# A mixer kernel's last LSTM chunk in parts of two steps, with the quantised weights made before its first part and turned within its steps

**Trace summary.** One profiled execution on the slowest core, in us unless ns is written; L12 is line 12 of the kernel. 1 busy time (PEld: TensorE's weight loads), 2 busy tenths in 40 slices (PEclk: granted clock), 3 DMA queues, 4 the chain that ended last, 5 costly groups with the idle time before them and its releaser, 6 DMA issues.

```text
span 826.1 us, 12385 instructions
## 1 busy us (share of the span) xinstructions
PE 584.3 (71%) x3344; PEld 476.6 (58%) x3344; DVE 579.5 (70%) x1397; ACT 459.4 (56%) x1000; POOL 265.0 (32%) x269
## 2 busy tenths in 40 slices
PE   6559999999999987669700005675664879999860
PEld 6458987779877766457500003454443668777650
DVE  6789776757666745567989895887844767677762
ACT  4646665556554434448698647786332456566540
POOL 0777752000720017100000000221377730077274
PEclk9999999999999999879955556998775989999995
DMA  9939542112321012000000004000012222245351
GB/s 337 353 106 319 166 109 59 45 31 73 102 54 44 20 55 52 17 0 1 0 0 0 0 0 152 1 1 0 19 52 89 89 81 78 77 127 159 91 137 61
DMA packets 67249, 65.21 MB, mean 79 GB/s; under 512 B 8306, under 2 KB 56946, under 8 KB 67188
## 3 DMA queue, kind: packets, MB, share of 16 engines
q1 hardware_dynamic: 58996, 47.52, 18.5%
q0 software_dynamic: 8192, 16.92, 7.2%
HBM read 31.34 MB, written 33.07 MB: 78 GB/s over the span
## 4 chain that ended last, share of the span: by engine, by line
PE 43%; DVE 20%; ACT 14%; POOL 10%; issue 9%; DMA 4%; POOLq 0%; DVEq 0%; SPq 0%; ACTq 0%
PE bank L581 4%; POOL xrows L1993 4%; PE bank L560 3%; PE bank L569 3%; ACT gate_s L1085 3%; PE bank L875 3%; POOL hrow L1972 3%; ACT gate_s L1097 3%; PE bank L561 3%; PE bank L562 3%; PE bank L515 3%; PE bank L601 2%; POOL xrows L1958 2%; PE bank L516 2%; PE bank L517 2%
## 5 line engine op out<-in xcount | busy, mean ns | idle before, releaser
L1972 POOL DMA_INDIRECT hrow<-yrows,idx x64 | 61.1, 955 | 167.2 <-DMA yrows<-ysb 148.6
L2006 POOL DMA_INDIRECT hsrow<-yrows,idx x64 | 60.8, 950 | 85.9 <-DMA yrows<-ysb 66.6
L1958 POOL DMA_INDIRECT xrows<-hrow,idx x64 | 66.1, 1034 | 40.7 <-DVE idx L1336 21.5
L581 PE MATMUL bank<-wall,hT_hi 128*128 (+1 forms) x255 | 77.7, 339 | 1.1 <-DVE wall L1301 0.6
L2012 POOL TENSOR_TENSOR wall<-wall_raw,wall 128x512 fp32r<-128x512 f32 x8 | 10.0, 1274 | 211.2 <-ACT wall L1170 211.2
L1993 POOL DMA_INDIRECT xrows<-hsrow,idx x64 | 61.8, 965 | 47.7 <-DVE idx L1336 28.5
L875 PE MATMUL bank<-wall,hT_hi 128*128 x170 | 61.1, 360 | 13.3 <-DVE hT_lo L1879 9.0
L1455 DVE SCALAR_TENSOR_TENSOR h<-bank,xg,silu 128x352 f32<-128x352 f32 x85 | 49.5, 582 | 20.6 <-ACT silu L992 11.0
L690 PE MATMUL bank<-con,tiny 128*1 128x128 f32 x5 | 1.8, 352 | 86.5 <-DVE tiny L1613 86.5
L560 PE MATMUL bank<-wall,xg_hi 128*128 x170 | 59.4, 349 | 1.8 <-DVE xg_lo L1441 1.8
L992 ACT ACTIVATE silu<-bank,xg 128x352 f32<-128x352 f32 x85 | 47.3, 556 | 22.4 <-PE bank L562 21.8
(11 more groups left out here) (332 smaller groups left out, 1954.8 us busy)
## 6 DMA issues: line engine op xcount, KB each, us to landing
yrows<-ysb SPq DMA_DIRECT2D x170, 64.0 KB
xrows<-zeros SPq DMA_DIRECT2D x11, 792.0 KB, 9.1
xg<-xrows SPq DMA_DIRECT2D x19, 264.0 KB, 3.5
xg<-xrows SPq DMA_DIRECT2D x19, 256.0 KB, 2.9
wall_raw<-in_w_up SPq DMA_DIRECT2D x8, 352.0 KB, 11.0
tok<-in_x SPq DMA_DIRECT2D x4, 512.0 KB, 9.0
wall_raw<-in_w SPq DMA_DIRECT2D x2, 1024.0 KB, 6.6
out<-orow SPq DMA_DIRECT2D x8, 256.0 KB, 2.2
```

Of the source, the lines that this page charges most:

```text
L581: last = pe.matmul(y, hT_hi[0:rows, n % 2, at], weights(n, rows, DOWN0 + 2 * P * c, 2 * P), start=(c == 0), stop=(c == 2))
L1958: nc.gpsimd.indirect_dma_start(out=xrows[c], out_offset=bass.IndirectOffsetOnAxis(ap=idx[:, k, s:s + 1], axis=0), in_=hrow[:, s, :], in_of ...
L1972: nc.gpsimd.indirect_dma_start(out=yg[:, k, s - STEP0[c], :], out_offset=None, in_=yrows[c], in_offset=bass.IndirectOffsetOnAxis(ap=idx[:, ...
L2006: nc.gpsimd.indirect_dma_start(out=yg3[q % 4][:, k, j, :], out_offset=None, in_=yrows3[c], in_offset=bass.IndirectOffsetOnAxis(ap=idx[:, k ...
```

**Timings so far.**

| what | value |
| --- | --- |
| time, median of 3 runs | 828.65 us (828.17 to 831.1) |
| the profiled execution: time, span | 827.88 us, 826.1 us |
| PE, DVE, ACT, POOL busy, share of the span | 71%, 70%, 56%, 32% |
| 24 gathers of the last chunk on POOL | first 305.33 us, last 334.65 us |
| last expert tile's store on its way; load of the raw weights issued | 303.55 us; 303.92 us |
| PE keeping itself busy ahead of the first part (36 matmuls) | 304.25 to 312.69 us |
| granted clock of TensorE, 303 to 334 / 334 to 347 / 352 to 362 us | 1.00 / 0.74 / 0.85 |
| gate matmuls of step 24 / step 26 (eight records) | 1.16 us / 2.08 us |
| PE idle ahead of step 26's gate matmuls; ahead of step 29's | 5.31 us; 2.50 us |
| scales of the weights (reduce, scale, reciprocal) | 347.77 us: 1.34, 0.18, 0.38 us |
| rounding (multiply, round, multiply) | 1.35 us, 0.76 us, 1.35 us |
| splitting: ACT `l1_hi` x3; DVE `l1_lo` x3 | 1.22 us; 362.10 us, 1.48 us |
| maximum over all states starts | 363.49 us |

**Computes.**

```python
def _L1_cond_ref(x, h0, Wx, Wh, b):                 # LSTM, 32 steps
    xW = jnp.einsum('ntd,dk->tnk', x, Wx) + b
    def step(carry, xw_t):
        prev_h, prev_c = carry
        a = xw_t + prev_h @ Wh
        i = sigmoid(a[:, :H]); f = sigmoid(a[:, H:2*H]); o = sigmoid(a[:, 2*H:3*H]); g = tanh(a[:, 3*H:])
        next_c = f * prev_c + i * g
        next_h = o * jnp.tanh(next_c)
        return ((next_h, next_c), next_h)
    ...
def lpbq_dequant(w):                                # blocks of 32 weights
    wb = w.reshape(O, I // 32, 32)
    s = jnp.maximum(jnp.max(jnp.abs(wb), axis=-1, keepdims=True) / 7, 1e-12)
    return (jnp.clip(jnp.round(wb / s), -8, 7) * s).reshape(O, I)
def _L1_ffn_ref(x, w_gate, w_up, w_down):
    x = act_qdq(x)                                  # one scale: max|x| of the whole tensor
    up = act_qdq(x @ lpbq_dequant(w_up).T)
    gate = act_qdq(x @ lpbq_dequant(w_gate).T)
    ...
x = x + _L0_ffn_ref(_L0_cond_ref(x, ...), ...)      # mixture of 8 experts
x = x + _L1_ffn_ref(_L1_cond_ref(x, cond, ...), ...)
```

**Change tried.** The last chunk's parts become six of 2 steps each. VectorE makes the quantised weights right after it has fetched the cell state, ahead of the first part's `combine`. TensorE turns them in three groups of 4, 4 and 1 tiles, at the end of steps 22, 24 and 26, through one PSUM bank; ScalarE copies a group's high half at the end of the same step, and VectorE takes the low half at the end of the next. Two of the matmuls that keep TensorE busy (`keep_awake`) fall away in each of steps 22 to 27. In SBUF `sig_s`, whose space holds the raw and the rounded weights, changes places with `l1_hi` and `l1_lo`.

```diff
--- before.py
+++ after.py
@@ -41,7 +41,7 @@
 NSLOT = 4 * len(GROUPS)
 FIRST_TILE = [n for n, (c, t, g, j) in enumerate(TILES) if j == 0]
 CHUNK_TILE = [sum(NT[:c]) for c in range(CHUNKS + 1)]
-SPLIT = [[2, 2, 4], [2, 2, 4, 4], [2, 2, 2, 2, 4]]
+SPLIT = [[2, 2, 4], [2, 2, 4, 4], [2, 2, 2, 2, 2, 2]]
 PARTS = [(c, STEP0[c] + sum(SPLIT[c][:k]), n) for c in range(CHUNKS) for k, n in enumerate(SPLIT[c])]
 PART_OF = [p for p, (c, s0, n) in enumerate(PARTS) for _ in range(n)]
 SLOT_OF = {}
@@ -54,6 +54,7 @@
 COMBINE_AT = [(at - (2 if PARTS[p][2] == 4 and k == 0 else 1), p, k) for at, p in PART_AT.items() for k in range(2)]
 TAIL = [s for s in range(S) if s not in SLOT_OF]
 TAIL_PARTS = {s: p for p, (c, s, n) in enumerate(PARTS) if s not in SLOT_OF}
+TURN_L1 = [TAIL[0] + 2, TAIL[0] + 4, TAIL[0] + 6]
 SLOTS = max(NTT, max(STEP_AT)) + 2
 TURNED = []
 for _n in range(-2, SLOTS):
@@ -227,10 +228,10 @@
 
 
         layer1 = ExitStack()
-        (gate_s, sig_s, l1_hi, l1_lo) = [
+        (gate_s, l1_hi, l1_lo, sig_s) = [
             layer1.enter_context(nc.sbuf_tensor(n, s, d)) for n, s, d in [
-                ("gate_s", [P, NB * 3 * N], F32), ("sig_s", [P, 2, 3 * N], F32),
-                ("l1_hi", [P, 9, P], F32R), ("l1_lo", [P, 9, P], F32R)]]
+                ("gate_s", [P, NB * 3 * N], F32), ("l1_hi", [P, 9, P], F32R), ("l1_lo", [P, 9, P], F32R),
+                ("sig_s", [P, 2, 3 * N], F32)]]
 
 
         dmod, ysT, rhs_q, lsc = [
@@ -659,6 +660,14 @@
                     if g != 3:
                         m.then_inc(zt_mm, 1)
 
+            def turn_l1(b):
+
+                pe.wait_ge(l1q_done, 1)
+                need(pe, l1_lo_done, b)
+                for n in range(4 * b, min(4 * b + 4, 9)):
+                    last = pe.transpose(GV[3][:, n % 4 * P:(n % 4 + 1) * P], l1_q[:, n * P:(n + 1) * P], ident)
+                last.then_inc(l1T_mm, 1)
+
             pe.wait_ge(cell_done, TAIL[0] + 1)
             pe.transpose(XT[:, 0:P], cell[:], ident).then_inc(h_turned, 1)
             keep_awake(36)
@@ -670,15 +679,12 @@
                     turn_x1(TAIL_PARTS[s + 2])
                 if s % 2 == 1 and s < S - 1:
                     gate_inputs(s + 1)
-                if s < S - 1:
+                if s in TURN_L1:
+                    turn_l1(TURN_L1.index(s))
+                elif s - 1 not in TURN_L1 and s < S - 1:
+                    if s > TURN_L1[-1]:
+                        pe.wait_ge(l1_lo_done, 3)
                     keep_awake(2)
-                else:
-
-                    pe.wait_ge(l1q_done, 1)
-                    for n in range(9):
-                        last = pe.transpose(GV[n // 4][:, n % 4 * P:(n % 4 + 1) * P],
-                                            l1_q[:, n * P:(n + 1) * P], ident)
-                    last.then_inc(l1T_mm, 1)
 
             spread = [0]
 
@@ -1040,16 +1046,19 @@
                     nc.scalar.activation(gact[:, g, :], gate_at(s, g), ACT.Tanh, scale=0.5,
                                          bias=prm("blT")[:, g:g + 1]).then_inc(gate_done, 1)
 
+            def high_l1(b):
+                act.wait_ge(l1T_mm, b + 1)
+                nc.scalar.copy(l1_hi[:, 4 * b:min(4 * b + 4, 9), :].rearrange("p n d -> p (n d)"),
+                               GV[3][:, 0:min(4, 9 - 4 * b) * P]).then_inc(l1_hi_done, 1)
+
             high_x1(TAIL_PARTS[TAIL[0]])
             for s in TAIL:
                 gate_tanh(s)
                 cell_tanh(s)
                 if s + 2 in TAIL_PARTS:
                     high_x1(TAIL_PARTS[s + 2])
-            act.wait_ge(l1T_mm, 1)
-            for b in range(3):
-                nc.scalar.copy(l1_hi[:, 4 * b:min(4 * b + 4, 9), :].rearrange("p n d -> p (n d)"),
-                               GV[b][:, 0:min(4, 9 - 4 * b) * P]).then_inc(l1_hi_done, 1)
+                if s in TURN_L1:
+                    high_l1(TURN_L1.index(s))
 
 
             act.wait_ge(factor_done, 1)
@@ -1571,39 +1580,36 @@
                                       apply_absolute_value=True).then_inc(part_max, 1)
                 if s + 2 in TAIL_PARTS:
                     low_x1(TAIL_PARTS[s + 2])
+                if s - 1 in TURN_L1:
+                    low_l1(TURN_L1.index(s - 1))
+
+            def low_l1(b):
+                dve.wait_ge(l1_hi_done, b + 1)
+                at = slice(4 * b, min(4 * b + 4, 9))
+                dve.tensor_tensor(l1_lo[:, at, :].rearrange("p n d -> p (n d)"), GV[3][:, 0:min(4, 9 - 4 * b) * P],
+                                  l1_hi[:, at, :].rearrange("p n d -> p (n d)").bitcast(F32),
+                                  ALU.subtract).then_inc(l1_lo_done, 1)
 
             dve.wait_ge(h_turned, TAIL[0] + 1)
             link(dve, dve.tensor_copy(cell_t[:], XT[:, 0:P]))
-            combine(TAIL_PARTS[TAIL[0]], 0)
-            combine(TAIL_PARTS[TAIL[0]], 1)
-            low_x1(TAIL_PARTS[TAIL[0]])
-            for s in TAIL[:-BS]:
-                step_t(s)
-
             raw = l1_raw.rearrange("p (g k) -> p g k", k=32)
             qv = l1_q.rearrange("p (g k) -> p g k", k=32)
             dve.wait_ge(l1w_in, 16)
             link(dve, dve.tensor_reduce(wscale[:, 0, :], raw, X, ALU.max, apply_absolute_value=True))
             link(dve, dve.tensor_scalar(wscale[:, 0, :], wscale[:, 0, :], 1.0 / 7.0, TINY, ALU.mult, ALU.max))
             link(dve, dve.reciprocal(wscale[:, 1, :], wscale[:, 0, :]))
-            for j in range(BS):
-                step_t(TAIL[-BS + j])
-                if j == 0:
-                    link(dve, dve.tensor_tensor(qv, raw, wide(wscale[:, 1, :], 32), ALU.mult))
-                    link(dve, dve.tensor_scalar(l1_q, l1_q, MAGIC, MAGIC, ALU.add, ALU.subtract))
-                if j == 1:
-                    dve.tensor_tensor(qv, qv, wide(wscale[:, 0, :], 32), ALU.mult).then_inc(l1q_done, 1)
-                if j == 2:
+            link(dve, dve.tensor_tensor(qv, raw, wide(wscale[:, 1, :], 32), ALU.mult))
+            link(dve, dve.tensor_scalar(l1_q, l1_q, MAGIC, MAGIC, ALU.add, ALU.subtract))
+            dve.tensor_tensor(qv, qv, wide(wscale[:, 0, :], 32), ALU.mult).then_inc(l1q_done, 1)
+            combine(TAIL_PARTS[TAIL[0]], 0)
+            combine(TAIL_PARTS[TAIL[0]], 1)
+            low_x1(TAIL_PARTS[TAIL[0]])
+            for s in TAIL:
+                step_t(s)
+                if s == S - 2:
                     link(dve, dve.tensor_scalar(ysT[:], prm("condT"), P ** -0.5, None, ALU.mult))
                     link(dve, dve.tensor_tensor(f1[:, 0, :], ysT[:], ysT[:], ALU.mult))
                     link(dve, dve.tensor_tensor(f1[:, 1, :], prm("l2w"), prm("l2w"), ALU.mult))
-            for b in range(3):
-                dve.wait_ge(l1_hi_done, b + 1)
-                at = slice(4 * b, min(4 * b + 4, 9))
-                dve.tensor_tensor(l1_lo[:, at, :].rearrange("p n d -> p (n d)"), GV[b][:, 0:min(4, 9 - 4 * b) * P],
-                                  l1_hi[:, at, :].rearrange("p n d -> p (n d)").bitcast(F32),
-                                  ALU.subtract).then_inc(l1_lo_done, 1)
-
             counted = [0]
 
             def whole_max(columns_at):
```

**After the run.** Faster: a run takes 0.57% less time than it did.

The changed kernel took 824.78 us (median of 10 runs, 823.12 to 827.4), beside 829.58 us for the kernel before in the same comparison. The ratio is 0.9943, with a 95% interval of 0.9928 to 0.9957, so the gain is about 4.7 us (3.6 to 6.0 us). The profiled execution took 825.68 us with a span of 823.7 us. The forecast was 822.8 us, 819.8 to 826.2 us.

The account below looks back on a forecast made before the run. Bound by a serial loop, each LSTM step waiting for the last state. 8.8 + 1.4 - 1.8 - 1.9 - 0.6 = 5.9 us gained, so 822.8 us, range 819.8 to 826.2 us.

Parts of the forecast that it names:

- The main mechanism: Steps 25 to 31: the 5.03 us wait for the part of four, TensorE's lower clock after it, and scales and rounding go.
- The gain in the loop: Steps 25 to 31: seven steps at 3.03 us, 21.2 us in place of 30.02 us, a gain of 8.8 us.
- turning and splitting in five steps: Within the steps: VectorE and ScalarE lose an estimated 0.2 to 0.6 us in each of five steps, 1.9 us.
- The low halves behind the last state: After the last state: the low halves, 1.48 us before, leave the path, a gain of 1.4 us.
- The making of the weights ahead of the first part: Chunk start: weights land 4.0 us after issue, making ends near 313.4 us, first combine starts 1.8 us later.
- the loss at the start: Chunk start: 1.8 us for the later first combine and 0.6 us for slow first matmuls on TensorE.
- a slow start of TensorE: Ahead of the first part: TensorE idles 2 us and may run its first matmuls slowly, 0.6 us on average.
- The way to a slower kernel that the forecast named: Last twelve steps: TensorE stays at the lower clock, some 3.9 us a step, kernel 831 us; chance of slower by over 0.5% 0.04.

**Why the prediction was right, and which terms were off.**

The forecast was a gain of 5.9 us, and 4.7 us were measured (3.6 to 6.0 us). The main mechanism was right; at the start of the chunk, and in part of the loop, the right size came of other causes than the forecast named. What lies ahead of the chunk shifts between executions, so the profiles are compared by the time from the issue of the raw weights' load.

**The main cause** of the 4.7 us gain is that the last four steps' expert rows come in two parts of two. Before, step 25 waited 5.03 us for eight gathers at once, and TensorE came out of the wait at half clock (granted 0.50, which is 1.2 GHz; eight gate records took 2.08 us, not 1.16 us). With the parts of two alone, and the weights left in their old place, the kernel already reached a ratio of 0.9945 to before, and the whole change 0.9943. The weights' move alone gave 0.9976, about 2 us.

**The gain in the loop** was put at 8.8 us for seven steps at 3.03 us, from which 1.9 us of turning and splitting in five steps had to come off. Steps 25 to 31 fell from 30.02 to 22.05 us and steps 21 to 24 rose from 12.10 to 12.77 us. Against an even pace 0.67 us were lost in the first stretch and 22.05 - 21.2 = 0.85 us in the second, 1.5 us together, so the two terms taken together were right to some 0.4 us. That is in part luck. Read step by step, the splitting cost 0.67 us in step 24, 0.28 us in step 26 and some 0.2 us in step 28, about 1.2 us. Another 0.65 us is a second slow spell of TensorE in step 25 (granted clock 0.50 from 337 to 340 us), for which the forecast had no term.

**The low halves behind the last state** were to give 1.4 us; the maximum started 1.28 us nearer to that state.

**The making of the weights ahead of the first part** was to delay the first combine by 1.8 us, because the load lands late and 5.5 us of work follow. It was delayed by 1.80 us, and in the two profiles that have the making and full clock (the weights' move alone, and the change with 44 filling matmuls) the state of step 20 came 1.78 and 1.84 us later than before. But the wait that ended last there was another, so the agreement is in part luck. In these two, and before, the state of step 20 comes 2.36 or 2.37 us after the second part's combine starts; the path through the first combine ends 0.3 to 0.4 us earlier, by the idle time of ScalarE ahead of the state's `Tanh`. The second part's combine started 1.77 and 1.83 us later than before, because the last of its gathers was issued 1.76 and 1.78 us later: two gathers ahead of it took about twice as long beside VectorE's multiplications. The forecast had no such term. When the last two operations of the making were moved behind the first part, the first combine was back in its place and the second part's combine still came 1.95 us late, so nothing was won.

**The term that was mis-sized** is the loss at the start. The forecast allowed 2.4 us, 1.8 us for the making and 0.6 us for a slow start of TensorE; in the profiled execution it was 3.44 us. With this and the measured sizes of the other terms the sum is 8.8 + 1.28 - 1.5 - 3.44 = 5.14 us, where the forecast had 5.9 us. Of the 3.44 us, 2.80 us are the second part's combine: 1.74 us because its last gather was issued later, and 1.06 us more between that issue and the combine, whose cause stays open. From the load's issue the combine starts at 12.77 us before and at 15.57 us after; its line before and after:

```profile
316.69 1.26 DVE L1476 SCALAR_TENSOR_TENSOR tok<-hrow,cw,tok 128x128 f32<-128x128 f32 x4 [1.99 <-DMA hrow<-yrows,idx]
...
320.58 1.26 DVE L1485 SCALAR_TENSOR_TENSOR tok<-hrow,cw,tok 128x128 f32<-128x128 f32 x4 [3.12 <-DMA hrow<-yrows,idx]
```

TensorE stood at half clock from the first input matmuls on, and the state came 3.00 us after that combine and not 2.37 us, so the slow clock adds 0.63 us on top of the late data; had the data come as in the two profiles at full clock, it would, by estimate, have cost about 1.65 us (18.57 us against 16.91 and 16.97 us).

The reason given for the slow start, that TensorE idles 2 us ahead of the first part, was not borne out. A kernel with that same idle time, 2.13 us, kept full clock; and a kernel with only the parts changed, which idles 0.57 us there, fell to half clock in the middle of the same input matmuls. With 44 filling matmuls for 36 the profile had full clock, but the time was not apart from the change.

**What the forecast didn't see** is that the two halves of the change don't add up. In the profiles the parts alone bring the maximum 4.45 us earlier and the weights alone 2.58 us, which together is 7.03 us, and the change brought 5.14 us. Of the 1.89 us between them 0.39 us lie at the start and 1.50 us in steps 25 to 31. There the kernel with the weights alone got back 0.56 us of what it had lost, because step 25 still waited for its gathers (4.48 us). It got back no more, since the gathers that it waited for were late as well. The rest is not assigned to a cause: each of the three kernels has a slow spell of TensorE in these steps, and each at another place.

The way to a slower kernel that the forecast named, the lower clock through all twelve steps, came only in part: there were two spells, at the start and in step 25, and most steps between and behind them took 2.93 to 2.95 us.

**What to carry to other kernels.**

When a loop waits for a group of transfers, look at how many of them the wait covers: here one line that halved the last group, and by it also let each half be read later, brought nearly the whole gain. Work that is moved into an engine's idle time is free only as far as its inputs are there; here the load landed 4.07 us after its issue, into a gap that ended 3.7 us later, with 5.5 us of work behind it. A later wait absorbs a delay only as far as what it waits for isn't delayed too: with the weights moved alone, the wait in step 25 gave back 0.56 us of 2.38 us, because the same work had held up the gathers. And where two paths end close together, as at the start here, freeing one of them wins nothing: so changes are to be summed on the chain, not each by itself.

**What the runs showed of the hardware that was not expected.**

**The slow spell of TensorE's clock falls in different places with the same work ahead of it.** The kernel with only the parts changed does exactly what the kernel before does up to step 20's gate matmuls, with idle gaps of nearly the same length. Before, the twelve input matmuls ran at full clock; here the clock fell among them (each line is one matmul of 256 columns, in TensorE's timeline of that kernel):

```profile
315.61 0.28 PE L649 MATMUL bank<-xs_hi,wx_hi 128*128 128x256 f32 x1
...
315.96 0.41 PE L649 MATMUL bank<-xs_hi,wx_hi 128*128 128x256 f32 x1
...
317.24 1.91 PE L657 MATMUL bank<-xh,par 128*128 128x128 f32 x8
```

The windows of that kernel give a granted clock of 0.97 from 315 to 316 us and 0.50 from 316 to 319 us; its state of step 20 came 1.27 us later than before. One profile thus says little of what a short idle gap costs. The Trainium skill, "TensorE: Matmul & The Clock Gate", section "What's actually happening", says of a kernel's first matmuls that the point of change depends on the phase at which they meet the gate, and that it differs between runs of one kernel. That the spells in the middle of these kernels fall in different places fits it, but no run here shows the phase.

**A gather that GpSimd issues during VectorE's 1.36 us multiplication waits for the multiplication's end.** These are GpSimd's lines of the timeline after:

```profile
310.17 0.94 POOL L1978 DMA_INDIRECT hrow<-yrows,idx  x1 [0.30 <-issue]
311.42 1.95 POOL L1978 DMA_INDIRECT hrow<-yrows,idx  x1 [0.30 <-issue]
313.68 1.79 POOL L1978 DMA_INDIRECT hrow<-yrows,idx  x1 [0.30 <-issue]
315.77 0.94 POOL L1978 DMA_INDIRECT hrow<-yrows,idx  x1 [0.30 <-issue]
```

The two long ones start inside the multiplications at 311.10 and 313.29 us, and end 0.91 and 0.82 us after these do (312.46 and 314.65 us); the one beside the reduction at 309.08 us keeps 0.94 us. In the kernel with the rounding later it is the same: a gather that starts inside the first multiplication takes 1.95 us and ends 0.83 us after it. Beside the combines, which are four multiplications of about 0.3 us each, a gather took 0.94 to 1.08 us. In the changed kernel the two long gathers put the second part's last gather 1.74 us later than before, which delayed the state of step 20; in its late steps, where no combine waits, the shift cost nothing. The Trainium skill, "SBUF — State Buffer", section "Who interferes with whom", says that a VectorE instruction with two inputs in SBUF and a GpSimd instruction that reads SBUF exclude each other, and that whichever comes first holds the port for its whole length; the lengths beside the long multiplications agree. The same section infers that such a multiplication leaves the making of descriptors alone; here the gathers were held, and the measurement decides.
